# Rotary k of the cross blocks: one projection, two transfers between partition halves, and GpSimd's products

**Trace summary.** One profiled execution on the slowest core, in us unless ns is written; L12 is line 12 of the kernel. 1 busy time (PEld: TensorE's weight loads), 2 busy tenths in 40 slices (PEclk: granted clock), 3 DMA queues, 4 the chain that ended last, 5 costly groups with the idle time before them and its releaser, 6 DMA issues.

```text
span 262.0 us, 6038 instructions
## 1 busy us (share of the span) xinstructions
PE 234.3 (89%) x2015; PEld 177.2 (68%) x2015; DVE 205.4 (78%) x533; ACT 150.1 (57%) x358; POOL 132.7 (51%) x220
## 2 busy tenths in 40 slices
PE   3797798999997998988998999999999999999991
PEld 1443555776674575754565557788879999899990
DVE  5868655678678688897799887886769979999982
ACT  2311165665674475765667557777575588477660
POOL 4518045345545465475648104354334756597791
PEclk9999799999999899997999799999999999999997
DMA  6377286350446443455250074422213333349600
GB/s 200 103 205 190 69 220 205 85 135 4 114 129 265 90 137 112 111 154 140 75 167 8 6 134 73 88 64 81 70 40 74 98 113 66 85 106 150 124 12 20
DMA packets 23607, 28.33 MB, mean 108 GB/s; under 512 B 2728, under 2 KB 20328, under 8 KB 22728
## 3 DMA queue, kind: packets, MB, share of 16 engines
q1 hardware_dynamic: 21784, 26.57, 39.9%
q10 hardware_dynamic: 1792, 1.38, 1.9%
HBM read 24.01 MB, written 3.74 MB: 106 GB/s over the span
## 4 chain that ended last, share of the span: by engine, by line
PE 56%; DVE 19%; DMA 7%; issue 7%; POOL 5%; ACT 3%; SPq 1%; POOLq 0%; ACTq 0%; DVEq 0%
PE ps_o L576 10%; PE ps_s L713 9%; PE ps_s L535 8%; DVE row_max L826 7%; PE ps_t L556 6%; PE ps_a L638 4%; POOL h_full L1267 4%; PE ps_s L529 3%; PE ps_a L742 3%; PE ps_e L661 3%; DMA q_stack<-scratch_parts 3%; DVE k_stack L957 2%; PE ps_t L713 2%; DMA scratch_parts<-probs 2%; PE ps_o L742 2%
## 5 line engine op out<-in xcount | busy, mean ns | idle before, releaser
L826 DVE TENSOR_REDUCE row_max<-ps_s 128x2 f32<-128x384 f32 (+1 forms) x128 | 75.8, 620 | 21.8 <-PE ps_s L535 18.9
L1014 ACT ACTIVATE probs<-ps_t 128x384 f32<-128x384 f32 (+1 forms) x128 | 67.6, 543 | 36.6 <-PE ps_t L556 36.1
L535 PE MATMUL ps_s<-k_stack,q_stack 72*128 72x192 bf16 (+1 forms) x256 | 47.1, 266 | 4.7 <-DVE row_max L826 3.8
L556 PE MATMUL ps_t<-q_stack,k_stack 75*128 75x192 bf16 (+1 forms) x256 | 46.4, 262 | 0.0
L1267 POOL TENSOR_TENSOR h_full<-q_stack,k_stack 128x256 f32<-128x256 f32 x35 | 29.6, 861 | 18.0 <-DVE q_stack L950 12.1
L535 PEld LDWEIGHTS ps_s<-k_stack,q_stack 72*128 72x128 bf16 x256 | 22.3, 100 | 21.6 <-DVE row_max L826 7.6
L576 PE MATMUL ps_o<-probs,v_ones 128*32 128x192 f32 (+1 forms) x512 | 32.4, 373 | 1.1 <-ACT probs L1014 1.1
L1256 POOL TENSOR_SCALAR_AFFINE_SELECT probs<-probs 128x128 f32<-128x128 f32 (+1 forms) x64 | 20.2, 350 | 25.8 <-ACT probs L1014 25.8
L1267 POOL TENSOR_TENSOR h_full<-q_stack 128x256 f32<-128x256 f32 x29 | 24.0, 838 | 17.5 <-DVE q_stack L950 9.1
L713 PE MATMUL ps_s<-y2T_hi,w_gu_hi 128*128 128x256 f32 x94 | 29.0, 309 | 1.1 <-issue 0.6
L556 PEld LDWEIGHTS ps_t<-q_stack,k_stack 75*128 75x128 bf16 x256 | 24.3, 99 | 6.6
(11 more groups left out here) (164 smaller groups left out, 517.0 us busy)
## 6 DMA issues: line engine op xcount, KB each, us to landing
k_stack<-scratch_w SPq DMA_DIRECT2D x35, 128.0 KB, 3.1
k_stack<-scratch_parts SPq DMA_DIRECT2D x21, 192.0 KB
q_stack<-scratch_w SPq DMA_DIRECT2D x29, 128.0 KB, 2.9
q_stack<-scratch_parts SPq DMA_DIRECT2D x8, 288.0 KB
w_gu<-w_gu_dram SPq DMA_DIRECT2D x9, 256.0 KB, 5.5
q_stack<-scratch_parts SPq DMA_DIRECT2D x3, 576.0 KB
scratch_parts<-k_parts SPq DMA_DIRECT2D x21, 64.0 KB
scratch_parts<-q_parts SPq DMA_DIRECT2D x6, 192.0 KB, 2.5
```

The lines of the kernel that those rows point to most:

```text
L535: last = pe.matmul(dst[:, k * width:(k + 1) * width], q_stack[j % NS][0:KS_ROWS, h, qt * P:(qt + 1) * P], k_stack[j % NS][0:KS_ROWS, h, k0 ...
L556: last = pe.matmul(dst[:, kt * width:(kt + 1) * width], k_stack[j % NS][0:KT_ROWS, h, kt * P:(kt + 1) * P], q_stack[j % NS][0:KT_ROWS, h, ...
L826: dve.tensor_reduce(row_max[j % 2][:, qt, 2 * pair:2 * pair + 2], ps_s[unit % 2][:, 0:2 * width].rearrange("p (k w) -> p k w", k=2), AX.X, ...
L1014: act.activation(probs[:, unit % PT_RING, 0:width], ps_t[unit % 2][:, 0:width], ACT.Exp, scale=SCALE).then_inc(exp_done, 1)
```

**Timings so far.**

- median of 3 runs: 264.34 us (261.85 to 266.06)
- the profiled execution: 263.76 us, its span 262.0 us
- granted TensorE clock, mean: 0.967 of full speed
- TensorE busy: 234.3 us (89%)
- VectorE busy: 205.4 us (78%)
- ScalarE busy: 150.1 us (57%)
- GpSimd busy: 132.7 us (51%)
- chain that ended last: TensorE 56%, VectorE 19%, DMA 7%, issue 7%, GpSimd 5%, ScalarE 3%
- busy from 40 to 82 us (42 us): TensorE 39.98, VectorE 30.84, ScalarE 24.95, GpSimd 20.76
- busy from 82 to 130 us (48 us): TensorE 43.62, VectorE 38.35, ScalarE 28.71, GpSimd 26.94

**Reference program.**

```python
def rotate_half(x):
    x1, x2 = jnp.split(x, 2, axis=-1)
    return jnp.concatenate([-x2, x1], axis=-1)
...
q = proj(query, Wq, bq)
k = proj(key, Wk, bk)
v = proj(value, Wv, bv)
...
q = q * cos + rotate_half(q) * sin
k = k * cos + rotate_half(k) * sin
attn = jnp.einsum('bhqd,bhkd->bhqk', q, k) * scale
attn_w = jax.nn.softmax(attn, axis=-1)
```

**Patch.** The second projection of k (with the swapped weights) is dropped. ScalarE adds the bias to the one that is left and writes it to SBUF. Two transfers on SyncE's queue copy partitions 0 to 63 into 64 to 127 of a second buffer, and 64 to 127 into 0 to 63. GpSimd multiplies the two buffers by the cosine and by the signed sine, and then sums them as before. VectorE no longer touches k of the cross blocks. The sum moves from step 16 j - 47 to 16 j - 41, the three parts from -45 and -43 to -39 and -37, and the read of the stacked k from -37 to -34. q is left as it was.

```diff
-CROSS_AT = {"k": -47, "k_hi": -45, "k_mid": -43, "k_stack": -37, "q": -34, "q_hi": -33, "q_mid": -32, "q_stack": -32, "v": -29,
+CROSS_AT = {"k": -47, "k_rope": -41, "k_hi": -39, "k_mid": -37, "k_stack": -34, "q": -34, "q_hi": -33, "q_mid": -32, "q_stack": -32, "v": -29,
...
+        k_swapped, k_turned = sem("k_swapped"), sem("k_turned")
...
+                    if name == "k":
+                        sp.wait_ge(roped[1], j - B + 1)
+                        if j > B:
+                            sp.wait_ge(full_ready[1], turn_of(1, j - 1) + 1)
+                        for half in range(2):
+                            sp.dma_start(rope[1][P // 2 * (1 - half):P // 2 * (2 - half), 1, :],
+                                         rope[1][P // 2 * half:P // 2 * (half + 1), 0, :]).then_inc(k_swapped, 16)
...
-                        pairs = [(w_cross[:, WK, :], ctxT), (w_cross[:, WKS, :], ctxT)]
+                        pairs = [(w_cross[:, WK, :], ctxT)]
...
             def rope_side(side, j):
-                b0 = (XQ, XK)[side]
-                if side == 1:
-                    dve.wait_ge(a_filled, a_turn("k", j) + 1)
-                else:
-                    dve.wait_ge(a_filled, a_turn("q", j) + 1)
+                b0 = XQ
+                dve.wait_ge(a_filled, a_turn("q", j) + 1)
...
-                if name == "k":
-                    rope_side(1, j)
...
+                if name == "k":
+                    act.wait_ge(a_filled, a_turn("k", j) + 1)
+                    if j > B:
+                        act.wait_ge(full_ready[1], turn_of(1, j - 1) + 1)
+                    act.activation(rope[1][:, 0, :], ps_a[:, 0:S], ACT.Identity,
+                                   bias=bias[:, XK:XK + 1]).then_inc(roped[1], 1)
...
-                if name == "k":
+                if name == "k_rope":
+                    pool.wait_ge(roped[1], j - B + 1)
+                    pool.wait_ge(k_swapped, 32 * (j - B + 1))
+                    if j == B:
+                        pool.wait_ge(ld_cross, 64)
+                    for i, table in enumerate((cos_t, sin_t)):
+                        ins = pool.tensor_tensor(rope[1][:, i, :], rope[1][:, i, :], table[:, :], ALU.mult)
+                    ins.then_inc(k_turned, 1)
+                    pool.wait_ge(k_turned, j - B + 1)
                     sum_rope(1, j)
```

**Estimate beforehand.** TensorE, close to full while local blocks run, was taken to set the pace, with VectorE's row maxima taking turns on the chain. 264.3 - 1.8 (TensorE) - 1.0 (VectorE) + 2.0 (latency) = 263.5 us, range 260.3 to 267.3.

**Outcome.** New time over old: 1.053, so slower.

The changed kernel took 277.51 us (median, 274.88 to 280.16) against 263.10 us for the kernel before in the same runs: a ratio of 1.053, with a 95% interval from 1.039 to 1.068. The profiled execution was the longest of the four, at 280.16 us, 2.7 us above the median.

The account below looks back on a forecast made before the run.

Parts of the forecast that it names:

- The swap leaves at about 75 us and lands at about 78 in the second cross block: SyncE's queue, busy from 73.14 to 74.83 us with q's read, issues the swap next; it lands behind 576 KB of q.
- k is whole at about 81 us instead of 72.5: Second cross block: after the swap lands at about 78 us, GpSimd needs 2.2 us for two products and the sum.
- Its harm is rstd behind k's sum, 0.5 to 1 us in each of three blocks: GpSimd's rstd, which VectorE's layer norm waits for, stands behind k's sum and split in program order; about 2 us lost.
- The latency term of the sum: The added 2.0 us in the forecast total, for 0.5 to 1 us lost in each of three blocks through GpSimd's order.
- The strongest way to slower: Swap lands later behind q's reads, exponentials wait behind k's sum on ScalarE, rstd 2 us late every block: about 270 us.
- Removed work is worth 2.8 us (TensorE 1.8, VectorE 1.0): Half of k's projection passes save TensorE 0.44 us per block over four; VectorE's dropped multiplications, 3.8 us, show about 1.
- If nothing waits, about 259.5 us: The fast case: no engine is held by the swap and all of VectorE's saved time may show, giving about 259.5 us.

**Why the prediction was wrong.**

The main cause: the swap of k stands on SyncE's queue behind the read of q, which itself waits for q's scratch. GpSimd waits for it 20.4 us in three blocks, and as each engine works in program order, ScalarE, VectorE and then TensorE wait too. With only the place of the transfers on that queue changed in these blocks, to ahead of q's read, GpSimd's wait fell to 2.9 us and the ratio to the kernel before from 1.053 to 1.002 (0.995 to 1.009), a ratio that rests on three of ten executions; the median of all ten was 267.2 us, 1.5% above the kernel before in the same runs, against 277.5 us for the changed kernel. With the transfers issued by ScalarE the kernel took 265.96 us (1.009). With the transfers left out, so that the rotated half of k was not computed, it took 263.57 us (0.998), while GpSimd did all its products at the same steps.

Point by point:

- *The swap leaves at about 75 us and lands at about 78 in the second cross block.* The queue was read rightly, the landing was not: the swap left at 76.2 and GpSimd began at 81.3 us, 3.3 us later than forecast. The two transfers took 3.8 to 4.4 us each from issue to landing in these blocks, behind 576 KB of q. Issued ahead of that read they took 1.9 to 2.2 us.
- *k is whole at about 81 us instead of 72.5.* It was 83.5 us. The forecast's own terms, 78 and 2.2, give 80.2 us.
- *Its harm is rstd behind k's sum, 0.5 to 1 us in each of three blocks.* This is the step that failed. VectorE's wait for rstd went from 1.1 to 11.3 us in four blocks, up to 4.1 us in one, and ScalarE waited 15.0 us for k's sum, up to 4.8 us in one, with exponentials behind it. In the three blocks 12.8 us were lost (70.1 against 57.3 us from TensorE's projection of q in the first cross block to that in the fourth, in executions of 280.2 and 263.8 us), so 4.3 us per block. The latency term of the sum, 2.0 us, stands against these 12.8 us. It counted rstd behind k's sum and left out ScalarE's exponentials behind the same sum, and it rested on the early landing: GpSimd had reached the product at 74.5 us, so that data at 78 us meant a hold of 3.5 us, and the 3.3 us by which it came later made that 6.84 us. Less 3.3 us each, the waits of that block would have been 1.1 us for ScalarE and 0.1 us for VectorE, instead of 4.4 and 3.4 us; that is an estimate by subtraction, and no run shows it.
- *The strongest way to slower: the swap lands later still, ScalarE waits for k's sum with exponentials behind it, and rstd comes 2 us late in every block, about 270 us.* That is what happened, with waits of VectorE for rstd of 3.4 to 4.1 us in three blocks in place of 2 us. Slower by over 2% was given a chance of 14%.
- *That way named two holds, ScalarE's at k's sum and VectorE's at rstd.* Taking away one of them alone did not lower the time. With the cut into parts two steps later, ScalarE's wait fell from 15.0 to 4.3 us, but TensorE then waited 11.6 us for the layer norm, against 3.5 us in the changed kernel, and the time was 280.25 us. With the products themselves three steps later, GpSimd did not wait at all for the transfer, but the time was 277.79 us. TensorE then was idle for 9.1 us of the three blocks instead of 15.0, but its clock was lower (0.86), the layer norm took longer, and TensorE waited 4.6 us for the stacked q; which of these made up the time is open.
- *Removed work is worth 2.8 us (TensorE 1.8, VectorE 1.0).* Not seen. Without the transfers the kernel was as fast as before, with an interval of 0.994 to 1.003, so the net gain is at most about 1.7 us. That run has one more ScalarE activation of 0.47 us per block, so a small gain may be hidden in it.
- *If nothing waits, about 259.5 us.* The forecast's own terms, 264.3 less 1.8 and 3.8, give 258.7 us. Without the transfers it was 263.57 us.
- *TensorE's clock.* The forecast had no term for it. It was granted at half rate (1.2 GHz) from 86 to 92 us behind the stall, and at half rate from 85 to 87 in the kernel before. Over the three blocks it went from 0.96 to 0.88 of full speed. Of the 12.8 us lost there, 9.6 us are TensorE standing idle and 3.2 us are TensorE busy for longer, although half of k's projection was gone; the second part is the one that goes with the clock.

What stays open: the 3.6 us that the changed kernel's profiled execution lost outside the three blocks; 1.4 us of them were there when k's first projection began. And the 1.9% that was left when projection and transfers came two steps earlier: 7.4 us of waits for the stacked q show there, two of the four outside the three blocks, but no run took them away. And the 1.5% that was left, all ten executions taken, with the transfers ahead of q's read.

**What to carry to other kernels.**

When a step gets a transfer into its middle, price the engine that waits for it, not only the data's last consumer: take the step at which it is due, the time at which its queue is free to issue it, the data that other transfers put on the DMA engines just ahead of it, and count all that stands behind the waiting instruction. On an in-order issue queue a short transfer that is ready belongs ahead of a transfer that waits on a semaphore; there the kernel was 0.2% slower than before the change by the ratio and 1.5% by the median of all executions, behind it 5%. The Trainium skill, "DMA: Bandwidth & Descriptors", Rules for kernel authors, gives the general form, issue early and wait late: here the issue had been made late by its neighbour.

**What the runs showed of the hardware.**

- A 64 KB transfer between partition halves took 1.9 to 2.2 us from issue to landing ahead of q's read, and 3.8 to 4.4 us behind its 576 KB. Behind the 1152 KB that SyncE had issued up to 2.8 us earlier in the first cross block it took 5.7 to 6.0 us from SyncE's queue, and 5.9 to 6.2 us from ScalarE's: another queue did not make it faster.
- VectorE's two normalizing instructions (128x128, f32) took 0.69 us together in the first three blocks of the kernel before. With GpSimd's f32 products running beside them they took 1.41 to 1.66 us in all four cross blocks of the run with later products. No run isolated why.
